# Final-pass evacuation moved ahead of the transposes, bf16 transposes, and stores issued by GpSimd

## What was changed

Four things change. The evacuation of the second half of chunk c and its final stage are emitted right after `emit_pro(c+1)`, ahead of `emit_mid(c+1)`, and `emit_mid` and `emit_midb` are joined again. ScalarE writes a bf16 copy of `xn`, which is transposed by bf16 matmuls in place of f32 transposes. Two tiny VectorE operations become one. The output stores are issued by GpSimd instead of SyncE.

```diff
+        xnb_t = sb("xnb", [128, D], BF16)
...
-            x1 = V([nwd], lambda e: e.tensor_tensor(st[:, 9:10], st[:, 0:1], st[:, 7:8], OP.mult))
-            x2b_ = V([x1], lambda e: e.tensor_single_scalar(st[:, 9:10], st[:, 9:10], -1.0, OP.mult))
+            x2b_ = V([nwd], lambda e: e.tensor_scalar(st[:, 9:10], st[:, 0:1], st[:, 7:8], -1.0, OP.mult, OP.mult))
...
+            dep_xnb = R[c - 1].get("t1b") if c >= 1 else None
+            rc["xnbd"] = S([rc["xn"], dep_xnb], lambda e, xn=xn: e.activation(xnb_t[:], xn[:], AF.Identity, bias=0.0, scale=1.0))
             rc["am"] = V([rc["xn"]], lambda e, xn=xn: e.reduce_max(st[:, 10:11], xn[:], axis=AX, apply_absolute_value=True))
...
-                    deps = [rc["xn"], L["eyef"]]
+                    deps = [rc["xnbd"], L["eyeb"]]
...
-                    tlast = T(deps, lambda e, j=j, b=b, bank=bank, xn=xn: e.transpose(
-                        bank[:, 128 * b:128 * (b + 1)], xn[:, 128 * j:128 * (j + 1)], eyef[:]),
-                        inc=(b == 3))
+                    tlast = T(deps, lambda e, j=j, b=b, bank=bank: e.matmul(
+                        bank[:, 128 * b:128 * (b + 1)], xnb_t[:, 128 * j:128 * (j + 1)], eyeb[:],
+                        start=True, stop=True, skip_group_check=True), inc=(b == 3))
...
-                rc[f"store{h}"] = dma(f"d_o{h}", [oo], dout[seq, t0:t0 + CH, 1024 * h:1024 * (h + 1)], o_t[h][:])
+                rc[f"store{h}"] = dma(f"d_o{h}", [oo], dout[seq, t0:t0 + CH, 1024 * h:1024 * (h + 1)], o_t[h][:], eng="gpsimd")
...
                 emit_mid(c)
-                if c >= 1:
-                    emit_big_evacs(c - 1, 1)
-                    emit_echunk(c - 1)
-                emit_midb(c)
                 emit_big_half(c, 0)
                 emit_mid2(c)
                 emit_big_evacs(c, 0)
                 emit_slast(c)
                 emit_big_half(c, 1)
                 if c + 1 < NCH:
                     emit_pro(c + 1)
+                emit_big_evacs(c, 1)
...
-            emit_big_evacs(NCH - 1, 1)
-            emit_echunk(NCH - 1)
+                emit_echunk(c)
```

More of the change, by code:

```diff
@@ L220, in build_nc, with dma @@
             sems[dname] = es.enter_context(nc.semaphore(dname))
-        def dma(sem, deps, out, in_):
-            return P.op("sync", deps, lambda e, o=out, i=in_: e.dma_start(out=o, in_=i),
+        def dma(sem, deps, out, in_, eng="sync"):
+            return P.op(eng, deps, lambda e, o=out, i=in_: e.dma_start(out=o, in_=i),
                         dma_sem=sem)
@@ L457, in emit_pro @@
             rc["st0"] = nwd
-            x1 = V([nwd], lambda e: e.tensor_tensor(st[:, 9:10], st[:, 0:1], st[:, 7:8], OP.mult))
-            x2b_ = V([x1], lambda e: e.tensor_single_scalar(st[:, 9:10], st[:, 9:10], -1.0, OP.mult))
+            x2b_ = V([nwd], lambda e: e.tensor_scalar(st[:, 9:10], st[:, 0:1], st[:, 7:8], -1.0, OP.mult, OP.mult))
             dep_xn1 = R[c - 2].get("x2a3") if c >= 2 else None
             dep_xn2 = R[c - 2].get("q8") if c >= 2 else None
-            dep_xn3 = R[c - 2].get("t1b") if c >= 2 else None
+            dep_xn3 = R[c - 2].get("xnbd") if c >= 2 else None
             if c == 0:
@@ L536, in emit_mid @@
             rc["ixb"] = ixb
-            rc["t1e"] = t1e
             if TRUNC == 22:
                 rc["last"] = [t2e[3], t1e[3]]
[L540 to L544, removed]
                 return
[L546 to L553, removed]
             dep_prow = R[c - 1].get("rm2e") if c >= 1 else None
```

## The computation

```python
xn = layernorm(x)                                  # per token, D = 2048
# recurrent branch: LN, rank-8 scan, skip, residual, then LN, rank-32 FFN, residual
s = attn_ref(xn, gamma, beta, W_in, ..., W_up, b_up)
# quantized branch
xq = fake_quant(xn, 8, -1)                         # per token
kq = fake_quant(kernel, 8, 0)                      # per column, 2048 x 2048
y  = relu(xq @ kq + fake_quant(bias, 8, -1))
g  = silu(fake_quant(y, 8, -1))                    # per token over all 2048 columns
out = x + s * g                                    # x: (16, 2048, 2048) f32
```

## Baseline

| | |
|---|---|
| median of 3 runs | 2570.53 us (2569.44 to 2587.28) |
| the profiled execution's time / its span | 2570.38 us / 2568.8 us |
| cores | 2556.6 to 2568.8 us, granted clock 0.716 to 0.727 |
| PE / DVE / ACT / POOL busy | 53% / 45% / 26% / 12% |
| chain that ended last, by engine | DVE 33%, PE 30%, issue 16%, ACT 15%, POOL 3% |
| L456, once per chunk: first and last start | 471.9 and 2480.3 us |

### One profiled run, no edit

The page is one execution under the profiler, slowest core; times in us unless marked ns, Lnnn a source line. Parts: engine busy times, 40 slices in busy tenths (PEclk is TensorE's granted clock), DMA queues, the critical chain, the costliest instruction groups (busy, mean ns, idle before and its releaser), DMA issues.

```text
span 2568.8 us, 26987 instructions; the slowest of 8 cores (2556.6 to 2568.8 us)
## 1 busy us (share of the span) xinstructions
PE 1373.2 (53%) x5025; PEld 603.9 (24%) x5025; DVE 1150.6 (45%) x2855; ACT 675.1 (26%) x740; POOL 298.6 (12%) x132
## 2 busy tenths in 40 slices
PE   1434334455555555555555555566565555555554
PEld 1222222222222222222222222222222222222221
DVE  4333333444444444444444444444444444444442
ACT  0111111222222222222222222222222222222222
POOL 0000000011111111111111111111111111111112
PEclk9999999966666666655666666655655666666666
DMA  1111112011111111111111111110111111111110
GB/s 30 39 44 50 34 49 66 0 33 33 34 33 33 34 33 33 33 33 33 33 31 33 29 31 32 32 28 27 33 34 26 33 33 33 33 33 33 33 33 33
DMA packets 56491, 86.47 MB, mean 34 GB/s; under 512 B 11118, under 2 KB 44014, under 8 KB 52206
## 3 DMA queue, kind: packets, MB, share of 16 engines
q1 hardware_dynamic: 56348, 84.75, 13.0%
HBM read 51.17 MB, written 33.55 MB: 33 GB/s over the span
## 4 chain that ended last, share of the span: by engine, by line
DVE 33%; PE 30%; issue 16%; ACT 15%; POOL 3%; DVEq 2%; SPq 1%; ACTq 0%; DMA 0%; POOLq 0%
PE py L716 12%; PE pb L527 5%; DVE x L619 4%; DVE x2tmp L618 3%; POOL s L803 3%; PE pb L409 3%; PE pb L375 3%; DVE st L472 3%; PE pb L580 3%; ACT u L480 3%; ACT xn L468 3%; DVE s L694 3%; ACT qbf L482 3%; DVE t L449 2%; DVEq L73 2%
## 5 line engine op out<-in xcount | busy, mean ns | idle before, releaser
L716 PE MATMUL py<-kq,ixqT 128*128 128x512 bf16 x2048 | 590.2, 460 | 48.8 <-DVE x L619 31.2
L803 POOL TENSOR_TENSOR s<-g,s 128x1024 f32<-128x1024 f32 x64 | 150.0, 2344 | 2249.1 <-ACT g L798 2249.1
L716 PEld LDWEIGHTS py<-kq,ixqT 128*128 128x128 bf16 x2048 | 232.9, 114 | 408.5 <-issue 279.4
L562 PE MATMUL pff<-eyef,st 128*1 128x128 f32 x32 | 11.9, 372 | 391.4 <-ACT augrow L560 391.4
L643 ACT ACTIVATE sqscr<-x 128x512 f32<-128x512 f32 x128 | 80.8, 631 | 413.7 <-DVE x L619 412.4
L510 PE MATMUL pb<-eyef,xn 128*128 128x128 f32 x512 | 133.3, 348 | 84.7 <-DVE xnT L514 51.8
L527 PE MATMUL pb<-eyeb,qbf 128*128 128x128 bf16 x512 | 125.9, 265 | 62.9 <-ACT qbf L482 54.4
L456 ACT ACTIVATE st<-nw 128x2 f32<-128x2 f32 x32 | 6.6, 206 | 569.2 <-DVE nw L455 569.1
L807 POOL TENSOR_TENSOR o<-s,x 128x1024 f32<-128x1024 f32 x64 | 149.7, 2340 | 17.5 <-POOL s L803 17.5
L789 ACT ACTIVATE qi<-t,st 128x1024 int32<-128x1024 f32 x64 | 73.0, 1141 | 284.0 <-DVE st L785 258.7
L563 DVE CAST r1aug<-pff 1x128 bf16<-1x128 f32 x32 | 8.9, 279 | 301.8 <-PE pff L562 301.8
(11 more groups left out here) (173 smaller groups left out, 1926.2 us busy)
## 6 DMA issues: line engine op xcount, KB each, us to landing
x<-L_attn_x SPq DMA_DIRECT2D x32, 1024.0 KB, 8.6
out<-o SPq DMA_DIRECT2D x64, 512.0 KB, 3.4
xn<-L_ffn_kernel SPq DMA_DIRECT2D x128, 64.0 KB, 2.0
s<-L_ffn_kernel SPq DMA_DIRECT2D x128, 64.0 KB, 2.1
wint<-L_attn_W_in SPq DMA_DIRECT2D x16, 4.0 KB
wdnt<-L_attn_W_down SPq DMA_DIRECT2D x16, 16.0 KB
x<-L_attn_W_up SPq DMA_DIRECT2D x1, 256.0 KB
eyef<-c_eye_f SPq DMA_DIRECT2D x1, 64.0 KB
```

The costliest lines, as they stand in the source:

```text
L716: mmlast = T(deps, lambda e, j=j, qq=qq, fofs=fofs, ixb=ixb: e.matmul(py[qq][:], ixb[:, 128 * j:128 * (j + 1)], kq[:, D * j + fofs:D * j + ...
L803: sg = G([e4, rc["s1"], rc.get("tap_s")], lambda e, h=h: e.tensor_tensor(sb_[:, 1024 * h:1024 * (h + 1)], g_t[:], sb_[:, 1024 * h:1024 * ( ...
```

## Measured

The edit saved 8.5% of the run time.

The changed kernel takes 2355.0 us in the median (2350.99 to 2358.36), the kernel before 2570.73 us beside it. The ratio is 0.9151, with a 95% interval of 0.9132 to 0.9170: 215.7 us less, or 6.96 us for each of the 31 chunks that follow another. The profiled execution has a span of 2353.4 us, with core spans of 2346.8 to 2353.4 us. The predicted time was 2330 us, the range 2290 to 2380 us.

A forecast was written before the change was run, and what follows sets the result against it. No engine was taken to bound the kernel, but a chain through all of them once per chunk. 8.2 + 0.3 - 0.8 = 7.7 us for 31 chunks, 239 us off 2570, gave 2331; predicted 2330 us, range 2290 to 2380.

The forecast's parts named there:

- The main cause: Ahead of L562 PE idles 12.56 us: augrow sits on ScalarE behind the previous chunk's final stage, late because evacuation follows transposes.
- The size of the saving: Final stage directly behind qbf starts augrow 8.2 us sooner per chunk; the merged VectorE operation saves some 0.3 us more.
- The transposes are off the chain: qbf transposes move back over 1 us but end ahead of augrow; bf16 copy fills ScalarE's wait for the maximum; no cost.
- The give-back: At L588 on VectorE, overlapping GpSimd work with its own stores between adds an estimated 0.8 us of waiting per chunk.
- The danger that I gave 3% to: Stores cost GpSimd 5 us each and hold VectorE: 10 us more per chunk against 8.5 saved, about 2615 us; chance 0.03.

## Looking back

### Why the prediction was right, and where its sum was off

**The main cause: right.** The time fell because a tiny ScalarE copy, augrow, which lets TensorE go on, no longer stood behind a late final stage (quantization, Silu, combination) of the chunk before. That stage was late because the evacuation that feeds it stood behind the next chunk's transposes on VectorE. In the changed kernel augrow starts 18.29 us after the chunk's normalization (xn) instead of 26.79. The new order alone, on the kernel before, took 2314.3 us against 2561.4 (ratio 0.9047); all the other parts of the change without the order took 2599.1 us (1.0147). And in the old order, with only augrow and its transpose moved ahead of the final stage, the kernel took 2273.7 us (0.8852): it is augrow's place that counts, and not when ScalarE and GpSimd carry out the final stage. What remained there of the late evacuation was a wait of 2.31 us on VectorE.

**The size of the saving: right.** The prediction counted 8.2 us per chunk for augrow, from the start of the final stage directly behind ScalarE's copy qbf of the quantized chunk, and 0.3 us for the merged operation. Measured were 8.50 and 0.3 us: the final stage starts with no gap behind qbf and takes 8.62 us up to augrow, as it did before.

**The transposes are off the chain: borne out as far as the runs go.** The bf16 copy and transposes were never run by themselves. The kernel with them and the merged operation, but with the stores on SyncE, took 0.8975 of the time before, and the one without them 0.9047, with intervals that overlap. In the means per chunk, the merged operation makes up 0.3 of the 0.49 us between them, and the first half of the product 0.19 us; the stretches in which the transposes lie are equal, 18.28 us in both. The traces agree with the prediction's reasons. ScalarE starts to quantize 5.43 us after xn before and 5.44 after, so the bf16 copy, 1.91 us, did fit into its wait for the maximum. The transposes of qbf end 2.57 us ahead of augrow in the changed kernel, in the mean.

**The give-back: forecast at under half of its size, for want of a term.** The prediction took off 0.8 us per chunk for VectorE being held by GpSimd, an estimate without a working. That hold grew by 1.00 us, in the stretch from augrow to the end of the skip term x2, which holds the scan; that the estimate came near is in part luck. A second loss of 0.89 us, in the first half (32 matmuls) of the 2048-wide product, the prediction did not have at all. So 8.50 + 0.3 - 1.00 - 0.89 = 6.9 us per chunk stand against 8.2 + 0.3 - 0.8 = 7.7. The loss is 1.1 us larger than forecast and the saving 0.3 us larger, and the difference of 0.8 us, 31 times, is the 25 us by which 2355.0 us lies above 2330.

- The 1.00 us is the stores' doing: the new order by itself does not add to GpSimd's hold. With the stores put back on SyncE that stretch took 15.34 us, as before the change (16.34 with them on GpSimd), and the order alone left it at 15.35. Each store takes 0.56 + 0.59 us of GpSimd between its operations. One of the two stands ahead of GpSimd's last addition, which therefore ends later by 1.24 us in the mean. VectorE's scan, 0.47 us unloaded, waits for it: 2373 ns in the median. With GpSimd's final addition left out of the kernel, the stretch took 14.33 us, and the scan and its two neighbours were all at their unloaded lengths. I had named the stores as the strongest danger, at 5 us each; they do occupy GpSimd, but for 1.15 us each, and what reaches the chain is 1.0 us per chunk and not 10.
- The 0.89 us is TensorE's clock. The first half starts at 1.2 GHz and ends at 2.4 GHz. In this stretch the clock stood at the lower level for 3.52 us per chunk before and for 5.32 us in the changed kernel, and half of the 1.80 us between them is 0.90 us. The stretch without half of its time at the lower level is 7.88 or 7.89 us in all eight kernels. Its whole length is 9.65 us before, 10.54 in the changed kernel, 10.17 with the order alone, 9.63 with the final addition left out and 9.98 with the stores on SyncE. Why the clock stays low for longer in one kernel than in another is not shown: no part of the change explains these values by itself. Eight more matmuls before the x2 steps and four between them raised the clock ahead of the product, but it was low again when the product began, and the stretch stayed at 10.39 us.
- Together, the stores on GpSimd cost 1.55 us per chunk (57.92 - 56.37), 48 us over 31 chunks, and some 3 us once at the end; by the two ratios it is 45 us (0.9151 - 0.8975 of 2562 us). Of the 1.55 us, 1.00 is GpSimd's hold on VectorE and 0.56 (10.54 - 9.98) is this clock.

**The danger that I gave 3% to** (the stores costing 10 us more per chunk, 2615 us) did not come, but the other parts without the order did make the kernel 1.5% slower. The change as a whole is faster because the order saves more than the stores cost.

The Trainium skill, on the page SBUF — State Buffer, section "Who interferes with whom", states that a GpSimd instruction and a VectorE instruction that needs the second port pair block each other for the whole instruction, and that a VectorE instruction with at most one SBUF input, outside the two-port modes, is left alone. The trace agrees: the scan with two SBUF inputs, the tensor_scalar ahead of it from SBUF to SBUF and the cast behind it are the ones held (up to 2565, 2462 and 2043 ns against 471, 274 and 214). In one chunk near the middle the cast started at 1536.32 us and ended at 1538.36, and GpSimd's addition at 1538.29. The addition just before these three, with one of its two inputs in PSUM, takes 0.27 to 0.28 us in every chunk, though GpSimd works beside it (1533.13 to 1535.48 us in that chunk, the addition at 1534.91).

The Trainium skill, on the page DMA: Bandwidth & Descriptors, section "SWDGE vs HWDGE vs iDMA", says that transfers issued from GpSimd have their descriptors computed in software and that the hardware path sets up faster. The trace agrees: 4.3 us from issue to landing for the stores, against 3.4 before, beside the 0.59 us that the issue occupies on GpSimd.

### What to carry to other kernels

Engines work in the order in which their operations are emitted, so look for a tiny operation that another engine waits for and that stands behind a long, late stage on its own engine: an idle time of 12.56 us ahead of a 0.37 us matmul was the sign of it here, 8.5 us of the wait could be taken off, and moving that operation alone gave more than moving the stage. Test the parts of a combined change one at a time, since here three parts that looked free cost 1.5% together, and it was the stores. Before stores are handed to GpSimd, see what is next on its queue, and whether VectorE has small SBUF operations on the chain at that time.

### What the runs showed of the hardware that was not expected

- A VectorE operation of 8x128 elements, from SBUF to SBUF, takes 0.27 us alone and up to 2.46 us when it is issued while GpSimd works. The hold moves to whichever of the neighbouring operations meets one of GpSimd's: the tensor_scalar ahead of the scan before (1358 ns in the median), the scan itself after (2373 ns). The sum of the stretch has to be read, not one line.
- A store of 512 KB issued by GpSimd shows 0.59 us on it and 0.56 us of idle time ahead of that, and makes the next operation start 1.2 us after the addition ends, where it followed at once before.
- The clock of TensorE rose to 0.93 in a stretch of 3.9 us that was filled with matmuls of 512 columns, and fell again in the 7.6 us behind it although TensorE showed 4.88 us of busy time there, with matmuls of 2, 8 or 9 rows of the array and four of 128 rows and 256 columns. Which of these, or what else, let it fall, no run here shows.
- In no arrangement did the first half of the product run at the higher level throughout. In the chunks shown, its 32 matmuls took 8.98 us before and 9.97 us after; at the spacing of the higher level (22 weight loads in 4.69 us of the kernel before, 0.213 us each) they would take 6.8 us, by estimate. In the 28 chunks of the table the clock was at the lower level when the product began, in all eight kernels, and stayed there for at least 2.66 us of the stretch.
